# An attention and expert layer on one core: two of six down-projection blocks as half-precision products, the output normalised on another engine, and a new instruction order

### Which function is being tuned?

```python
q, k, v = X @ Wq.T + bq, X @ Wk.T + bk, X @ Wv.T + bv
scores = where(j > i, -inf, q @ k.T / sqrt(128))       # 512 x 512 for each sequence
x = layernorm(X + softmax(scores, axis=-2) @ v)        # over the query axis i
# router: 8 experts in 2 groups, the best group, its 2 best experts, weights cw that sum to 2.5
r = maximum(einsum('th,eih->tei', x, up_weights), 0)   # 8 experts of width 64
routed = einsum('tei,ehi,te->th', r * r, down_weights, cw)
sh = maximum(x @ shared_up_weight.T, 0)                # width 256
out = layernorm(x + routed + (sh * sh) @ shared_down_weight.T)
```

### What does the change do?

- The down projection of blocks 0 and 1 becomes twelve half-precision matmuls for each block (high and low parts of the squared block and of the weights) in place of four float32 ones. ScalarE squares these blocks twice, once in float32 and once in half precision; GpSimd makes the low part by a subtraction.
- All down weights are scaled once, in the first steps: ScalarE and VectorE make half-precision parts for blocks 0 and 1 and scaled float32 copies for the rest.
- The output is normalised on ScalarE as `rstd * z - mean * rstd`, where GpSimd makes the shift in two further small instructions; before it was on VectorE.
- PE, VectorE, ScalarE and GpSimd get a new order of instructions for a step, and the loads ahead of the first step are reordered. In the last two sequences the up projection of some blocks goes to banks that the scores no longer use.

Only added lines are shown, and unchanged helpers that merely take a sequence record `q` instead of indices are left out.

```diff
+SPLIT = (0, 1)
...
+        def up_bank(q, b):
+            return bank_s[b % 2] if b >= 4 and is_one_of(q, SEQ - 2, SEQ - 1) else bank_h[b % 2]
...
+            sp.wait_ge(xT_in[0], 16)
             sp.dma_start(gate_sb[:], gateT).then_inc(ups_in, 16)
             sp.dma_start(up_sb[:], up).then_inc(ups_in, 16)
+            sp.dma_start(down_sb[:], down).then_inc(downs_in, 16)
...
+            def low_part(q, b):
+                i = SPLIT.index(b)
+                after(pool, r2_set, NB, q.k, b + 1)
+                pool.tensor_tensor(r2_parts[i % NSLOT][:, LO], r2[b % 3][:], r2_parts[i % NSLOT][:, HI], ALU.subtract)\
+                    .then_inc(r2_lo, 1)
...
+            def z_rstd(q):
+                after(pool, z_stats, 1, q.k, 1)
+                after(pool, z_set, 1, q.k, 0)
+                pool.tensor_tensor(var_eps[1][:], mean_var[1][:, :, 1], eps_ln[:], ALU.add).then_inc(z_scale, 1)
+                pool.tensor_scalar(neg_mean[:], mean_var[1][:, :, 0], -1.0, 0.0, ALU.mult, ALU.add).then_inc(z_scale, 1)
+                after(pool, z_scale, 4, q.k, 1)
+                pool.tensor_tensor(rstd[1][:], var_eps[1][:], minus_half[:], ALU.pow).then_inc(z_scale, 1)
+                after(pool, z_scale, 4, q.k, 3)
+                pool.tensor_tensor(z_shift[:], neg_mean[:], rstd[1][:], ALU.mult).then_inc(z_scale, 1)
...
+            def step(k, A, B, C, D):
+                if C: routing_weight(C)
+                if C: low_part(C, 0)
+                if C: root_of_weight(C)
+                if C: low_part(C, 1)
+                if D: z_rstd(D)
+                if A and k != 0: scale_values(A)
+                if B: rank_differences(B)
+                if A: y_rstd(A)
...
+            act.dma_start(xT[0][:], XT[0]).then_inc(xT_in[0], 16)
...
+                for i, b in enumerate(SPLIT):
+                    last = act.mul(down_parts[:, HI, i], down_sb[:, b], over2[:, 2:3])
+                last.then_inc(parts_hi, 1)
+                for i, b in enumerate(WHOLE):
+                    act.mul(down_unit[:, i], down_sb[:, b], over2[:, 2:3]).then_inc(parts_hi, 1)
...
+            def normalise_z(q):
+                after(act, z_scale, 4, q.k, 4)
+                after(act, stored[q.par], 16, q.half, 16)
+                for t in range(NT):
+                    last = act.activation(z_out[q.par][:, t, :], z_sb[:, t, :], ACT.Identity, bias=z_shift[:, t:t + 1],
+                                          scale=rstd[1][:, t:t + 1])
+                last.then_inc(z_set, 1)
...
+            def square(q, b):
+                after_gated(act, q, b)
+                after_r2_read(act, q, b - 3)
+                if b in SPLIT:
+                    i = SPLIT.index(b)
+                    act.activation(r2[b % 3][:], g_sb[b % 2][:], ACT.Square)
+                    after(act, down_done, NB, q.k, SPLIT[i - NSLOT] + 1 + (i - NSLOT) // NS * NB)
+                    act.activation(r2_parts[i % NSLOT][:, HI], g_sb[b % 2][:], ACT.Square).then_inc(r2_set, 1)
+                else:
+                    act.activation(r2[b % 3][:], g_sb[b % 2][:], ACT.Square).then_inc(r2_set, 1)
...
+            def step(k, A, B, C, D):
+                if C: gate_exponential(C)
+                if A: keep_projection(A)
+                if D: square(D, 3)
+                if D: square(D, 4)
+                if C: shared_relu(C, 0)
+                if D: square(D, 5)
+                if C: square(C, 0)
+                if k == 1: high_parts()
+                if C: shared_relu(C, 1)
+                if C: guess_root(C)
+                if C: square(C, 1)
+                if A: exponentials(A, 0)
+                if C: spread_root(C)
+                if B: keep_x1T_high(B)
+                if A: exponentials(A, 1)
+                if C: keep_rootT(C)
+                if C: square(C, 2)
+                if A: exponentials(A, 2)
+                if A: exponentials(A, 3)
+                if D: normalise_z(D)
...
+                dve.wait_ge(parts_hi, 2 + len(WHOLE))
+                for i, b in enumerate(SPLIT):
+                    last = dve.scalar_tensor_tensor(out=down_parts[:, LO, i], in0=down_sb[:, b], scalar=over2[:, 2:3],
+                                                    in1=down_parts[:, HI, i], op0=ALU.mult, op1=ALU.subtract)
+                prepared(last)
+                dve.wait_ge(experts_in, 16)
...
+            def step(k, A, B, C, D):
+                if C: route_link(C, 8)
+                if B: y_sums(B)
+                if B: y_statistics(B)
+                if C: route_link(C, 9)
+                if C: route_link(C, 10)
+                if k == 0: reduce_largest()
+                if C: route_link(C, 11)
+                if A: keep_values(A, 0)
+                if C: route_link(C, 12)
+                if A: keep_values(A, 1)
+                if C: route_end(C)
+                if A: key_max(A, 0)
+                if A: key_shift(A, 0)
+                if B: normalise_y(B)
+                if D: add_experts(D)
+                if A: key_max(A, 1)
+                if k == 1: split_experts()
+                if D: z_sums(D)
+                if A: key_shift(A, 1)
+                if D: z_statistics(D)
+                if B: keep_x1T_low(B)
+                if A: key_max(A, 2)
+                if C: gated(C, 2)
+                if A: key_shift(A, 2)
+                if A: key_max(A, 3)
+                if C: gated(C, 3)
+                if A: key_shift(A, 3)
+                if A: invert_sums(A)
+                if C: gated(C, 4)
+                if B: route_link(B, 0)
+                if B: route_link(B, 1)
+                if B: route_link(B, 2)
+                if B: route_link(B, 3)
+                if B: route_link(B, 4)
+                if B: route_link(B, 5)
+                if k == 0: scale_first_values()
+                if k == 0: split_gate()
+                if B: route_link(B, 6)
+                if C: gated(C, 5)
+                if A: attended(A)
...
+            def down_block(q, b):
+                if b == 0:
+                    after(pe, z_sum, 1, q.k, 0)
+                if b in SPLIT:
+                    i = SPLIT.index(b)
+                    after(pe, r2_lo, NS, q.k, i + 1)
                     for t in range(NT):
+                        for n, (w, r) in enumerate(PRODUCTS):
+                            last = pe.matmul(bank_y[:, t * E:(t + 1) * E], r2_parts[i % NSLOT][:, r, t * P:(t + 1) * P],
+                                             down_parts[:, w, i], start=(b == 0 and t == 0 and n == 0),
+                                             stop=(b == NB - 1 and n == 2), skip_group_check=True)
+                else:
+                    after(pe, r2_set, NB, q.k, b + 1)
                     for t in range(NT):
+                        last = pe.matmul(bank_y[:, t * E:(t + 1) * E], r2[b % 3][:, t * P:(t + 1) * P],
+                                         down_unit[:, WHOLE.index(b)], start=(b == 0 and t == 0), stop=(b == NB - 1),
+                                         skip_group_check=True)
+                last.then_inc(down_done, 1)
...
+            def step(k, A, B, C, D):
+                if k == 1: keep_warm(20)
+                if A and k != 2: project(A)
+                if B: attend(B)
+                if k == 0: keep_warm(7)
+                if A: values(A, 0)
+                if A: values(A, 1)
+                if D: down_block(D, 3)
+                if C: up_block(C, 0)
+                if k == 0: turn_largest()
+                if A: scores(A, 0)
+                if C: up_block(C, 1)
+                if D: down_block(D, 4)
+                if k == 0: spread_largest()
+                if D: down_block(D, 5)
+                if A: scores(A, 1)
+                if C: up_block(C, 2)
+                if B: turn_x1(B)
+                if C: up_block(C, 3)
+                if C: turn_root(C)
+                if A: scores(A, 2)
+                if C: down_block(C, 0)
+                if A: scores(A, 3)
+                if k == 1: project(s[2])
+                if C: down_block(C, 1)
+                if C: up_block(C, 4)
+                if B: gate_logits(B)
+                if C: up_block(C, 5)
+                if C: down_block(C, 2)
```

More of the change, by code:

```diff
@@ L12 @@
+from collections import namedtuple
 from contextlib import ExitStack
@@ L34 @@
 HI, LO = 0, 1
+Seq = namedtuple("Seq", "k ring par half")
+SPLIT = (0, 1)
 def layer_program(nc, X, XT, Wq, Wk, WvT, bq, bk, bv, gateT, gate_bias, up, down, out):
@@ L42, in layer_program @@
     SH = NB - 4
+    NS = len(SPLIT)
+    NSLOT = 3 if NS % 3 == 0 else NS
+    WHOLE = [b for b in range(NB) if b not in SPLIT]
     GROUP = NX // 2
@@ L132, in layer_program @@
         r2 = [sb(f"r2_{i}", [P, T]) for i in range(3)]
+        r2_parts = [sb(f"r2_parts{i}", [P, 2, T], F16) for i in range(NSLOT)]
         bank_a, bank_b = pb("bank_a"), pb("bank_b")
@@ L226, in _, with load, store @@
             sp.dma_start(gbias[:], row(gate_bias).to_broadcast([P, NX])).then_inc(experts_in, 16)
```

(224 more changed lines are left out.)

387 lines of the change are left out of this document (85 added, 302 removed).

### What does the profiler show before the change?

The page is one execution under the profiler, slowest core; times in us unless marked ns, Lnnn a source line. Parts: engine busy times, 40 slices in busy tenths (PEclk is TensorE's granted clock), DMA queues, the critical chain, the costliest instruction groups (busy, mean ns, idle before and its releaser), DMA issues.

```text
span 317.2 us, 7398 instructions
## 1 busy us (share of the span) xinstructions
PE 289.5 (91%) x2093; PEld 227.6 (72%) x2093; DVE 245.3 (77%) x945; ACT 161.6 (51%) x374; POOL 86.9 (27%) x191
## 2 busy tenths in 40 slices
PE   6893989999999999997999999997999999998690
PEld 4472767878878777876778777876778777886590
DVE  0478677888898888848899888858899888896553
ACT  2215274646556555645566555644566555655430
POOL 2002222133232323213232322223232322242211
PEclk9999899999999999999999999999999999999988
DMA  6211111020030303030030303030030301010101
GB/s 174 92 66 36 33 34 35 0 79 24 18 85 2 100 2 99 3 101 0 8 92 0 100 0 99 1 100 1 2 98 0 100 0 33 1 34 2 33 17 52
DMA packets 20669, 13.96 MB, mean 44 GB/s; under 512 B 1440, under 2 KB 18336, under 8 KB 20640
## 3 DMA queue, kind: packets, MB, share of 16 engines
q1 hardware_dynamic: 20208, 13.58, 14.6%
q10 hardware_dynamic: 432, 0.07, 0.1%
HBM read 9.45 MB, written 4.19 MB: 43 GB/s over the span
## 4 chain that ended last, share of the span: by engine, by line
PE 69%; DVE 11%; issue 8%; ACT 6%; POOL 3%; DMA 1%; POOLq 0%; DVEq 0%; SPq 0%; ACTq 0%
PE bank_y L726 20%; PE bank_h L718 16%; PE bank_o L767 11%; PE bank_s L746 9%; PE bank_a L733 4%; DVE g_sb L542 3%; ACT rootT L418 3%; PE bank_b L814 3%; PE bank_a L738 2%; DVE stats L570 2%; PE bank_b L738 2%; DMA xT<-XT 1%; PE bank_b L836 1%; ACT probsT L361 1%; DVE neg_max L558 1%
## 5 line engine op out<-in xcount | busy, mean ns | idle before, releaser
L726 PE MATMUL bank_y<-down_sb,r 128*128 128x128 f32 x768 | 105.0, 281 | 0.0
L726 PEld LDWEIGHTS bank_y<-down_sb,r 128*128 128x128 f32 x768 | 95.7, 193 | 12.1 <-issue 7.2
L718 PE MATMUL bank_h<-x1T,up_parts 128*128 128x512 f16 x288 | 78.2, 381 | 2.2 <-DVE g_sb L542 0.7
L373 ACT ACTIVATE r<-g_sb 128x512 f32<-128x512 f32 x96 | 60.2, 627 | 30.2 <-PE bank_y L726 23.3
L542 DVE SCALAR_TENSOR_TENSOR g_sb<-bank_h,rootT 128x512 f32<-128x512 f32 x64 | 42.1, 679 | 15.8 <-ACT rootT L418 15.3
L746 PE MATMUL bank_s<-xT,wT 128*128 128x512 f32 (+3 forms) x120 | 44.8, 458 | 3.6 <-ACT probsT L361 3.6
L767 PEld LDWEIGHTS bank_o<-vn,probsT 128*128 128x128 f32 x320 | 39.5, 198 | 8.2 <-issue 6.2
L767 PE MATMUL bank_o<-vn,probsT 128*128 128x128 f32 x320 | 40.0, 282 | 1.7 <-POOL vn L323 1.4
L361 ACT ACTIVATE probsT<-bank_s,shift 128x512 f32<-128x512 f32 (+3 forms) x60 | 31.9, 535 | 18.3 <-DVE shift L564 18.3
L718 PEld LDWEIGHTS bank_h<-x1T,up_parts 128*128 128x128 f16 x288 | 27.0, 99 | 18.9 <-DVE g_sb L542 5.8
L323 POOL TENSOR_TENSOR vn<-v_sb,prob_inv 128x512 f32<-128x512 f32 x15 | 16.3, 1088 | 84.5 <-DVE prob_inv L646 84.5
(11 more groups left out here) (112 smaller groups left out, 377.7 us busy)
## 6 DMA issues: line engine op xcount, KB each, us to landing
xT<-XT SPq DMA_DIRECT2D x16, 256.0 KB, 2.9
x_sb<-X SPq DMA_DIRECT2D x16, 256.0 KB, 3.2
out<-z_out SPq DMA_DIRECT2D x16, 256.0 KB, 2.3
up_sb<-up SPq DMA_DIRECT2D x1, 384.0 KB, 4.6
down_sb<-down SPq DMA_DIRECT2D x1, 384.0 KB, 5.4
wq_sb<-Wq SPq DMA_DIRECT2D x1, 64.0 KB, 2.2
wk_sb<-Wk SPq DMA_DIRECT2D x1, 64.0 KB, 2.3
bvr<-bv ACTq DMA_DIRECT2D x1, 64.0 KB, 3.3
```

Of the source, the lines that this page charges most:

```text
L373: act.activation(r2[b % 3][:], g_sb[b % 2][:], ACT.Square).then_inc(r2_set, 1)
L718: last = pe.matmul(bank_h[b % 2][:], up_parts[:, w, b], x1T[par][:, x], start=(n == 0), stop=(n == 2))
L726: last = pe.matmul(bank_y[:, t * E:(t + 1) * E], r2[b % 3][:, t * P:(t + 1) * P], down_sb[:, b], start=(b == 0 and t == 0), stop=(b == NB ...
```

### What were the times without the change?

| | |
|---|---|
| time, median of 3 runs | 319.32 us (318.94 to 319.77) |
| profiled execution: time, span | 319.07 us, 317.2 us |
| granted TensorE clock, mean | 0.985 |
| busy share of the span: PE, PEld, DVE, ACT, POOL | 91%, 72%, 77%, 51%, 27% |
| chain that ended last, by engine | PE 69%, DVE 11%, issue 8%, ACT 6%, POOL 3% |

### Faster or slower?

Change in run time: -3.3%.

The changed kernel takes 308.68 us (307.74 to 309.06, 4 runs) against 319.13 us, a ratio of 0.9667 with a 95% interval of 0.9638 to 0.9696: faster, and 0.8 us from the predicted 309.5 us. The time is near the forecast, but the parts of the forecast's sum are not.

What follows compares the result with a forecast made beforehand. TensorE was taken to bound the steady steps; 319.3 us less 5.4 (half-precision products), 3.4 (idle time won back) and 1 (the ends) gave 309.5 us, between 302 and 318.5 us.

Steps and rivals of the forecast that it cites:

- 5.4 us from half-precision products: Down blocks 0 and 1 on TensorE: 0.17 us less for each of 2 x 16 blocks, straight off the bounding engine.
- 3.4 us from idle time won back by the order: More matmuls between the root's transposes and up block 4 were to win back half of TensorE's 6.8 us idle.
- 1 us at the ends: Extra up banks take 1 us off the 1.8 us of TensorE idle from 290 us on; nothing net at the start.
- the forecast 0.78: Twelve half-precision matmuls of a down block, at 65 ns each, should take 0.78 us in place of 0.95 us.
- That VectorE gets lighter by 1.1 us a step and ScalarE heavier by 2.7 us: ScalarE gains two squares and four normalising instructions, 2.7 us on some 9.6 us a step, below the bound; VectorE loses 1.1 us.
- The strongest way to the other side: Early x1 transposes wait 0.8 us for the first norm in 14 steps, no idle won back: 325 us; slower, chance 0.14.

### Why was the prediction right in its time and wrong in its parts?

- **The main cause is the new order of instructions, which was taken for a third of the gain.** The forecast was 5.4 us from half-precision products, 3.4 us from idle time won back by the order, and 1 us at the ends. With the order alone (and the loads, banks and weight scaling that go with it), all down products in float32 and the output on VectorE, the kernel took 308.23 us, a ratio of 0.9669 to before; the full change took 308.68 us, a ratio of 0.9667.
- **That the half-precision products come straight off the engine that bounds the step: this step failed.** A block fell to 0.67 us and not only to the forecast 0.78. (The 0.95 us that was taken for the old block was read off another one; blocks 0 and 1 took 0.89 us in the old order, and take 0.95 us in the new one with float32 products.) But the old order with these products alone took 321.26 us, a ratio of 1.0084 to before, with steps only 0.15 us shorter and ends that cost 2.2 us more, and the changed kernel without them took 308.06 us. In the changed kernel they make a step 0.17 us shorter (16.89 to 16.72), some 2 us over twelve steps, and the two ends give it back: 1.3 us until sequence 3 and 1.4 us from sequence 15 on, for a cause that was not tried.
- **Where the block's gain went.** GpSimd's 1.16 us subtraction falls on VectorE's normalisation of x1 and stretches its mean from 346 to 509 ns; the gated block comes late, and TensorE waits 0.22 us for it at up block 4. With the subtraction put one chain later, and nothing else changed, the mean was 346 ns, the wait was gone, a step took 16.41 or 16.51 us and the kernel 304.99 us.
- **That more matmuls between the root's transposes and up block 4 take a wait out: right by the traces, and larger than the busy share showed.** That share printed 238.19 of 245 us, for modelled ends cover short waits. Read from start to start, the kernel before waits 0.31 us there in a steady step. In the new order with float32 products a step is 0.46 us shorter, 17.35 to 16.89: these 0.31 us, and 0.14 us because fewer float32 down blocks follow a short matmul. This split is read from the traces of the two kernels; taking only that wait out of the old order moved it to the gate logits and gave 325.21 us.
- **That the ends give 1 us: too small.** With the order alone 2.4 us went until sequence 3 and 2.2 us from sequence 15 on, 4.5 of 10.3 us of the span; with the whole change 1.8 and 0.7 us. Which of the moves at the ends did it was not tried.
- **That VectorE gets lighter by 1.1 us a step and ScalarE heavier by 2.7 us: the first was too large.** The busy times of one steady step before and after (length, then PE, PEld, VectorE, ScalarE, GpSimd):

```profile
171.90:189.25 17.35, 17.21 (x131) 13.69 (x130) 15.05 (x59) 9.82 (x24) 5.38 (x11) 1.00 0.17 46
```

```profile
165.49:182.21 16.72, 16.66 (x139) 12.91 (x137) 14.78 (x54) 11.93 (x30) 7.94 (x16) 1.00 0.16 48
```

  VectorE is lighter by 0.27 us only, for the stretched norm takes much of the output's share back: four of its instructions took 1.93 us in this step, and 1.1 us unstretched. ScalarE took 2.1 us more and stayed well below the bound, as forecast. Putting the output back on VectorE cost 2.8 us with the half-precision products (311.51 us; 1.4 to 2.0 us in the two executions with as high a granted clock), and 0.2 us, within the intervals, without them (308.23 against 308.06). So the move seems to pay only for what the products added.
- **The strongest way to the other side, a wait at the early transposes of x1 in each step,** didn't come in steady steps. At the two ends of the loop within the steps it did, 1.88 and 1.72 us, where the kernel before had waited 1.64 and 1.57 us for an exponential.

The time came out right by luck, because two errors cancelled: the products were put too high by all of their 5.4 us, and the order with the ends, forecast at 4.4 us, too low by about 6.

### What carries over to other kernels?

On a bound engine, measure a group from its start to the next group's start; a gap that no idle column shows can be a wait, and a faster instruction ahead of it then only lengthens it. A part of a change should be priced by what follows it in the order, and its helper work on other engines with it: 0.28 us saved on each of two blocks was worth 0.17 us a step, and 0.38 to 0.48 us once GpSimd's subtraction was moved. Where several engines have fixed orders, moving one wait can raise another, so try each move against the whole step.

### What did the runs show of the hardware?

A GpSimd subtraction of 128x512 from SBUF holds up VectorE's normalisation from SBUF to SBUF: its longest instruction was 1298 ns, about its own 340 ns plus most of the 1160 ns of GpSimd, and with the two apart the mean was 346 ns. GpSimd's first subtraction and VectorE's norm in one step of the changed kernel:

```profile
173.53 1.16 POOL L316 TENSOR_TENSOR r_parts<-r,r_parts 128x512 f16<-128x512 f32 x1 [0.29 <-ACT r_parts L468]
```

```profile
173.64 1.93 DVE L687 TENSOR_SCALAR x<-y_sb,mean_var,rstd 128x128 f32<-128x128 f32 x4
```

Four such instructions take 1.1 us alone and 1.93 us here. The Trainium skill (SBUF — State Buffer, "Who interferes with whom") says that only a pair of ports which VectorE and GpSimd share makes them contend, by an exclusive lock: whoever issues first has it for the whole instruction, and the other is blocked. The trace agrees with that: GpSimd started 0.11 us ahead, and VectorE's four ended some 0.8 us late. Not every VectorE instruction is held up: in the kernel with the later subtraction, that subtraction runs beside VectorE's sums of z, and four of these take 0.86 us as before.

Half-precision 128x128 matmuls ran at 0.67 us for twelve, 56 ns each with a new weight load for each, at a granted clock of 1.00. A float32 down block of four took 0.89 us behind other float32 work or a long up block, and 0.95 us behind the single short mask matmul.
